# Self-attention scores from each head's own 32 rows in four accumulated products, instead of one product over stacked parts

**Profiler page.** How to read it: one execution, slowest core, us unless ns; L and a number is a source line. 1 busy time by engine, 2 the same in 40 slices (tenths; PEclk the granted TensorE clock), 3 DMA queues, 4 the chain that set the end, 5 groups by cost and what they waited for, 6 DMA issues and landing times. The chain is left out here.

```text
span 1398.8 us, 30069 instructions
## 1 busy us (share of the span) xinstructions
PE 1353.8 (97%) x9746; PEld 1077.6 (77%) x9786; DVE 1017.6 (73%) x2975; ACT 815.1 (58%) x2100; POOL 498.6 (36%) x802
## 2 busy tenths in 40 slices
PE   6899999999999999989999999999998999999998
PEld 5788888888888888689999999999996444444443
DVE  4666666666666666577777767777665988898896
ACT  3577777777767767544344344443443667676765
POOL 4677777777777777210000000000001111111110
PEclk9899999999999999999999999999999999999999
DMA  6666666666666677577556665566646121222211
GB/s 207 168 168 173 170 176 171 173 173 168 167 167 167 169 190 210 165 224 214 182 182 202 210 199 171 181 199 212 189 151 201 63 67 67 70 75 75 73 67 46
DMA packets 110379, 220.44 MB, mean 158 GB/s; under 512 B 12832, under 2 KB 44048, under 8 KB 110320
## 3 DMA queue, kind: packets, MB, share of 16 engines
q1 hardware_dynamic: 110320, 219.70, 54.4%
HBM read 132.61 MB, written 28.31 MB: 115 GB/s over the span
## 5 line engine op out<-in xcount | busy, mean ns | idle before, releaser
L386 ACT ACTIVATE sa_probs<-sa_scores,sa_neg_max 112x224 f32<-112x224 f32 x256 | 116.5, 455 | 63.8 <-DVE sa_neg_max L519 63.8
L519 DVE CUSTOM_DVE_ANT_0 sa_scores<-sa_scores,sa_mask 112x224 f32<-112x224 f32 (+1 forms) x512 | 151.8, 368 | 0.1
L302 POOL TENSOR_TENSOR sa_probs<-sa_probs,sa_rsums 112x896 f32<-112x896 f32 x64 | 107.7, 1682 | 92.6 <-DVE sa_rsums L525 92.6
L43 POOL TENSOR_TENSOR rs_tmp<-mean_var,newton 112x2 f32<-112x2 f32 x32 | 6.4, 199 | 375.7 <-DVE mean_var L1307 370.5
L529 DVE COPY sa_probs_t<-sa_turned 112x336 f32<-112x336 f32 x128 | 64.3, 502 | 88.0 <-PE sa_turned L717 88.0
L43 POOL TENSOR_TENSOR tile_tmp<-tile_mean_var,tile_newton 128x1 f32<-128x1 f32 x28 | 5.4, 192 | 301.9 <-DVE tile_mean_var L1758 250.7
L1434 PE MATMUL ca_bank<-ca_pt_hi,ca_ctx_hi 125*128 125x224 f32 x384 | 105.3, 274 | 2.2 <-DVE ca_pt_lo L1353 2.2
L1434 PE MATMUL ca_bank<-ca_pt_lo,ca_ctx_hi 125*128 125x224 f32 x384 | 105.2, 274 | 0.0
L1434 PE MATMUL ca_bank<-ca_pt_hi,ca_ctx_lo 125*128 125x224 f32 x384 | 105.2, 274 | 0.0
L1936 PE MATMUL ff_down_psum<-ff_down_w,ff_h_t 128*128 128x512 bf16 x435 | 100.4, 379 | 1.0 <-ACT ff_h_t L1724 0.3
L717 PE MATMUL sa_turned<-identity,sa_probs 112*112 112x112 f32 x768 | 95.8, 261 | 3.3 <-POOL sa_probs L303 2.9
(11 more groups left out here) (216 smaller groups left out, 4370.3 us busy)
## 6 DMA issues: line engine op xcount, KB each, us to landing
sa_stacked<-sa_parts SPq DMA_DIRECT2D x512, 112.0 KB, 2.3
early<-in_context_t SPq DMA_DIRECT2D x32, 750.0 KB, 7.5
early<-in_context SPq DMA_DIRECT2D x32, 750.0 KB
x<-x_out SPq DMA_DIRECT2D x32, 448.0 KB, 4.1
sa_w_raw<-in_w_pieces SPq DMA_DIRECT2D x16, 768.0 KB, 6.5
ca_w_piece<-in_w_pieces SPq DMA_DIRECT2D x16, 768.0 KB, 5.0
x_in<-in_x SPq DMA_DIRECT2D x16, 448.0 KB, 4.1
sa_x_res<-in_x SPq DMA_DIRECT2D x16, 448.0 KB, 5.0
```

Of the source, the lines that this page charges most:

```text
L302: nc.gpsimd.tensor_tensor(probs[gp][:, :, 0:2 * T], probs[gp][:, :, 0:2 * T], late, ALU.mult)
L386: nc.scalar.activation(probs[gp][:, h, 0:2 * T], scores[0:T, h, 0:2 * T], ACT.Exp, scale=-1.0, bias=neg_max[gp][:, G + h:G + h + 1], accum ...
L519: last = nc.vector.tensor_tensor_reduce(block, block, rows, -1.0, -MASKED, ALU.add, ALU.min, neg_max[gp][:, n:n + 1])
```

**Old kernel.**

- median of 3 runs: 1402.91 us (1398.83 to 1405.73)
- the profiled execution's own time: 1400.58 us
- its span in the profile: 1398.8 us, granted clock 0.994
- TensorE matmuls busy: 1353.8 us (97%)
- TensorE weight loads busy: 1077.6 us (77%)
- VectorE busy: 1017.6 us (73%)
- ScalarE busy: 815.1 us (58%)
- GpSimd busy: 498.6 us (36%)
- stacking transfers: 512 issues of 112.0 KB, 2.3 us to landing

**Task.**

```python
x = x + _L0_attn_ref(_layernorm(x), w_qkv, w_out)
x = x + _L0_xattn_ref(_layernorm(x), ctx_1024, Wq, Wk, Wv)
x = x + _L0_ffn_ref(_layernorm(x), w_gate, w_up, w_down)

# the part of _L0_attn_ref that matters here; q and k are (B, 16, 224, 32)
scores = jnp.einsum('bhqd,bhkd->bhqk', q, k) / jnp.sqrt(jnp.float32(HD))
scores = jnp.where(causal, scores, NEG_INF)
probs = jax.nn.softmax(scores, axis=-1)
attn = jnp.einsum('bhqk,bhkd->bhqd', probs, v)
```

**Patch.** The stacked buffers, their semaphores and the transfers are removed. Scores read `parts` directly: for each of the two token blocks, four products, each for four heads, accumulate in PSUM; head h uses the 32 rows that start at 32h and its own bank. ScalarE's overwriting of `parts` waits for the scores that read it. The two handover increments per group now both fall into the last four matmuls of the group.

```diff
-            def stack(b, pair):
-                sp.wait_ge(qk_lo_ready, 4 * b + 2 * pair + 2)
-                for h in range(G):
-                    for product in range(4):
-                        q_part, k_part = product % 2, 2 + product // 2
-                        sp.dma_start(stacked[pair][32 * product:32 * product + 32, h].bitcast(F32),
-                                     parts[pair][32 * h:32 * h + 32, q_part:k_part + 1:k_part - q_part].bitcast(F32)
-                                     ).then_inc(stack_loaded[pair], 16)
...
             def qk_high(b, c):
                 act.wait_ge(qk_ready, 4 * b + c + 1)
-                if c % 2 == 0 and not (isinstance(b, int) and b == 0):
-                    act.wait_ge(stack_loaded[c // 2], 256 * b)
+                if not (isinstance(b, int) and b == 0):
+                    act.wait_ge(scores_psum, 8 * b + 2 * c - 6)
...
-            def half_scores(b, c, half):
+            def group_scores(b, c):
                 g = 4 * b + c
-                if c % 2 == 0 and half == 0:
-                    pe.wait_ge(stack_loaded[c // 2], 256 * b + 256)
-                if not (isinstance(g, int) and g == 0):
-                    pe.wait_ge(exp_ready, 2 * g + half - 1)
-                for h in (2 * half, 2 * half + 1):
-                    q, k = stacked[c // 2][:, h, 0, c % 2, :], stacked[c // 2][:, h, 1, c % 2, :]
-                    mm(scores[0:T, h, 0:2 * T], q[:, T:2 * T], k, start=True, stop=True, skip_group_check=True)
-                    last = mm(scores[0:T, h, 2 * T:3 * T], q[:, 0:T], k[:, 0:T], start=True, stop=True,
-                              skip_group_check=True)
-                last.then_inc(scores_psum, 1)
+                pe.wait_ge(qk_lo_ready, g + 1)
+                part = parts[c // 2]
+                for q_tokens, k_tokens, at in ((slice(T, 2 * T), slice(0, 2 * T), 0), (slice(0, T), slice(0, T), 2 * T)):
+                    for product in range(4):
+                        q_part, k_part = product // 2, 2 + product % 2
+                        for h in range(G):
+                            if at == 0 and product == 0 and h % 2 == 0 and not (isinstance(g, int) and g == 0):
+                                pe.wait_ge(exp_ready, 2 * g + h // 2 - 1)
+                            rows = slice(32 * h, 32 * h + 32)
+                            last = mm(scores[0:T, h, at:at + k_tokens.stop], part[rows, q_part, c % 2, q_tokens],
+                                      part[rows, k_part, c % 2, k_tokens], start=product == 0, stop=product == 3)
+                            if at and product == 3 and h % 2:
+                                last.then_inc(scores_psum, 1)
...
-                    half_scores(b, 0, 0)
-                    half_scores(b, 0, 1)
+                    group_scores(b, 0)
```

More of the change, by code:

```diff
@@ L96, in self_attention @@
         parts = [sb(f"parts{n}", [128, 4, 2, S], F32R) for n in range(2)]
-        stacked = [sb(f"stacked{n}", [128, G, 2, 2, S], F32R) for n in range(2)]
         v = [sb(f"v{n}", [T, 2, D], F32) for n in range(2)]
@@ L150, in self_attention @@
         qk_lo_ready = sem("qk_lo_ready")
-        stack_loaded = [sem(f"stack_loaded{n}") for n in range(2)]
         v_psum = sem("v_psum")
@@ L234, in body @@
                     handover.load_context(sp, context, 0)
-                if ahead and not before:
-                    stack(b + 1, 0)
                 if ahead and not (static and b == B - 2):
@@ L249, in body @@
                         sp.dma_start(w_raw[n][:], w.rearrange("(c p) n -> p c n", p=128)).then_inc(next_w_loaded, 16)
-                if ahead and before:
-                    stack(b + 1, 0)
                 if before:
@@ L260, in body @@
                         "p (m n) -> p m n", m=3)).then_inc(piece_loaded[p], 16)
-                if ahead:
-                    stack(b + 1, 1)
             whole_run(sp, body)
@@ L790, in body @@
                 if here:
-                    half_scores(b, 1, 0)
-                    half_scores(b, 1, 1)
+                    group_scores(b, 1)
                 if before:
@@ L819, in body @@
                 if here:
-                    half_scores(b, 2, 0)
-                    half_scores(b, 2, 1)
+                    group_scores(b, 2)
                 if ahead:
@@ L858, in body @@
                 if here:
-                    half_scores(b, 3, 0)
-                    half_scores(b, 3, 1)
+                    group_scores(b, 3)
                 if ahead:
```

**Forecast.** TensorE was taken to bound the kernel where the change acts. 1403 + 13 (second shape-change gap) + 5 (passes not perfectly parallel) - 3 (first scores not waiting for transfers) = 1418 us, range 1397 to 1500.

**Effect.** Change in run time: +0.5%.

| | before | after |
|---|---|---|
| median | 1402.01 us (12 runs, 1395.32 to 1405.73) | 1408.4 us (12 runs, 1405.55 to 1410.03) |
| ratio | 1 | 1.005, 95% interval 1.004 to 1.006 |
| span of the profiled execution | 1398.8 us | 1406.4 us |
| TensorE matmuls busy, records | 1353.8 us, 9746 | 1364.1 us, 11282 |
| bytes moved by transfers | 220.44 MB | 161.77 MB |

The changed kernel is slower by 0.5%, 6.4 us between the medians (5.6 to 8.4 by the interval), 7.6 us between the two profiled spans. I had forecast 15 us more.

What follows compares the result with a forecast made beforehand.

Steps and rivals of the forecast that it cites:

- Four heads side by side cost what one full-height matmul costs: In each group's scores: eight passes of 0.10 us, 0.8 us, no change, if row strips run in parallel.
- The step from the attend matmuls: Attend's column strips run side by side, 0.05 us per record; row strips in the scores were assumed to do the same.
- The term for imperfect passes: In the scores: 5 us added for passes not perfectly parallel, twice as much being issued per microsecond as in attend.
- The term for the change of shape: Behind each group's scores: a second gap of 0.2 us with its ramp, times 64 groups, 13 us added.
- The gain at the start: At the first scores: 3 us taken off because they no longer wait for transfers.
- Removing the transfers: In steady self-attention: the stacking transfers that disappear were not being waited for.
- The later handover: Between scores and softmax: handing both halves over together delays the first maxima by 0.4 us, which the softmax chain should absorb.
- Loads one after the other: In the scores: 32 loads at 0.10 us take 3.2 us a group, 2.4 more; kernel about 1550 us.
- an issue limit: In the scores: a limit on issuing, in between parallel and one-by-one loads, gives 1440 to 1460 us.
- passes bound by streaming alone: In the scores: short strips load in parallel, 0.6 us a group instead of 0.8, cancelling the added gap; 1398 us.

**Why the prediction was wrong.**

The direction and the main cause were foreseen, the size was not: 15 us forecast, 6.4 us measured, between the medians of 1402.0 and 1408.4 us. Two terms of the sum failed: 13 us for a second change of array shape, which measured 9 us, and 5 us for passes that don't run quite in parallel, which measured nothing.

**The main cause.** The changed kernel computes a group's scores in eight passes of four 32-row matmuls, one for each head, where the kernel before has eight matmuls of full height. Each group of scores now leaves the 32-row shape for the full-height one, and that change of shape holds TensorE for 0.14 us. TensorE is busy for all 505 us of the steady part of self-attention, so this goes into the end: eight groups take 69.40 us instead of 68.32. Over the 63 steps from the first group to the last the trace has 548.5 instead of 539.6 us, 8.9 us more; the first group starts 1.0 us earlier, which leaves 7.9 us, and the spans differ by 7.6 us. The three steps at the start, at a granted clock of 0.66 between 45 and 65 us against 0.74 before, are 1.1 us of the 8.9; the 57 steps behind them are 7.4 us, 0.13 us each, and the last three 0.3 us. One 32-row pass put into the kernel before, its own scores and transfers left as they were, brought the same 0.14 us beside its own 0.10 (1415.8 against 1399.7 us), and one full-height matmul between the two halves of the changed kernel's scores made it 20 us slower than the same matmul behind them.

**Four heads side by side cost what one full-height matmul costs.** Foretold, and so: passes of four matmuls and four loads begin 0.10 us apart, the pace of the full-height matmuls. The step from the attend matmuls, which use column strips, to row strips was sound. The Trainium skill's page "TensorEngine Tiling (Array Packing)", section "Key Properties", says that different tiles can execute weight loads and matmuls in parallel. The trace of the changed kernel agrees: four loads are under way at 310.26 us and eight at 310.34. Since four loads begin within 30 ns and the next four only 0.10 us after the first, the pace isn't set by issuing them one by one.

**The term for imperfect passes was wrong.** I added 5 us because more is issued per microsecond. It is nothing: with every product accumulated twice, 64 matmuls in a group instead of 32, the group took 0.81 us more, 0.10 us for each further pass of four.

**The term for the change of shape was too large.** I took 0.2 us a group, 13 us, from the 0.17 us that the loader stands idle ahead of the scores, plus a ramp; it is 0.14 us, 9 us. The idle time of the loader isn't the measure of such a change: behind the 32-row passes the loader is empty for only 0.06 us, and the step costs 0.14. The same section of the Trainium skill's page says that a change of tiling mode drains the engine. The trace agrees in that each change costs time: 0.14 us behind 112 columns, 0.21 us behind 224 columns, 0.13 us on the way back.

**The gain at the start was too large.** I took off 3 us for the first scores no longer waiting for transfers. TensorE had waited 1.7 us for them; the first scores start at 38.95 instead of 39.95 us, 1.0 us earlier, and by the fourth group, at 67.39 against 67.25 us, that lead is gone. Together, 9 + 0 - 1 = 8 us stands where I had 13 + 5 - 3 = 15; the errors of the first two terms add up to 9 us and outweigh the third. The 8 us are those of the traces; the 6.4 us between the medians have an interval of 5.6 to 8.4.

**Removing the transfers.** I had said that in the steady part they were not waited for. With the transfers put back into the changed kernel it took 1409.3 us, 1.0053 of the kernel before where the changed kernel is at 1.005, though their share of the transfer engines is back at 0.67.

**The later handover.** The changed kernel hands both halves of a group's scores over together, and I had said that the softmax chain absorbs it. With this alone put into the kernel before, the ratio is 0.9997 (0.9982 to 1.0011).

**The ways that were not taken.** Loads one after the other (1550 us), an issue limit (1440 to 1460 us) and passes bound by streaming alone (1398 us) all need a pace other than 0.10 us a pass, and it stayed there. Two of their prices don't come out of my own numbers: 64 times 2.4 us on 1403 is 1557 us, and streaming alone, by 0.2 us a group and with the 3 us at the start, gives 1400. My range did not hold the 1550 us that I had named; up to 1500 us it covered the issue limit, and was far too wide: the attend step, in which four heads lie side by side in column strips, already had eight loads in 0.16 us.

**What to carry to other kernels.**

Where TensorE is saturated, count changes of array shape as you count matmuls: here each costs 0.13 to 0.21 us, about as much as one or two whole matmuls of this size, while four 32-row matmuls in separate strips and banks cost no more than one of full height. Group the strip matmuls so that the shape is left once; by the one run that has both sizes, it is cheaper to end them with a short one. Taking 59 MB of transfers away was worth at most the 1.0 us at the start, since TensorE waited for them only there.

**What the runs showed of the hardware that was not expected.**

- Starts of matmuls and loads in different row strips come in bursts, four within 20 to 30 ns, and with 64 pairs in a row the pace stays at 0.10 us per four.
- Leaving the strip shape costs 0.21 us behind a matmul of 224 columns and 0.14 us behind one of 112. In the changed kernel the 32-row matmuls of 224 columns last 285 ns on average and those of 112 columns 245 ns, so the price rises with the length of the last matmul, as if it had to run out first; two sizes don't make this a rule.
- Doubling the products stopped TensorE for 3.0 to 3.3 us at each of four turns of its loop. The granted clock was 0.74 and then 0.60 in the 10 us behind such a stop, where it was 1.00 ahead of it; part of the 6.2 to 6.5 us per turn is that. The instruction transfers rose from 38 to 86 and came in every turn; that the loop body's length is the reason was not tested.
